# A graph network's score bound on one core: source lists on a count of their own, four weight staging buffers, zero rows one transfer at a time on ScalarE's queue

### Which function is being tuned?

```python
h = jnp.einsum('ni,hio->hno', x, W)                       # H = 8 heads
attn_src = jnp.einsum('hno,ho->hn', h, a_src[..., 0])
attn_dst = jnp.einsum('hno,ho->hn', h, a_dst[..., 0])
edge_attn = leaky_relu(attn_src[:, src] + attn_dst[:, dst], negative_slope=0.2)
edge_attn_exp = jnp.exp(edge_attn - jnp.max(edge_attn))   # the greatest score
attn_sum = jax.ops.segment_sum(edge_attn_exp.T, dst, num_segments=N)
attn_norm = edge_attn_exp / (attn_sum[dst].T + 1e-10)
out = jax.ops.segment_sum((attn_norm[..., None] * h[:, src]).transpose(1, 0, 2), dst, num_segments=N)
...
h = relu(_bn(einsum('bfd,edh->bfeh', x, W1) + b1, g1, be1, m1, v1))   # first expert layer: weights W1, W2, Wo
h = relu(_bn(einsum('bfeh,ehk->bfek', h, W2) + b2, g2, be2, m2, v2))
y = einsum('bfeh,ehd->bfed', h, Wo) + bo
```

### Which lines change?

Three things are regrouped in `bounds`, and one is moved out of it. The source list gets a semaphore of its own (`src_in`), so that GpSimd's gathers wait for it alone; the next window's lists are fetched once the last part's matmuls and gathers are done (`free`), ahead of that part's last VectorE operations. The weights go through four staging buffers in place of two, with four loads ahead, and eight blocks instead of four are split before the first window. The zero rows are issued by ScalarE after its last weight block, each after the one before has landed, where SyncE issued all nine after its last window. The node numbers (`node_i`) and the triangular matrix (`tri`) are made by GpSimd in `prepare`.

```diff
--- before.py
+++ after.py
@@ -128,6 +128,8 @@
...
                 k["over_row"] = sbuf(early, "over_row", [1, P])
+                k["node_i"] = sbuf(early, "node_i0", [P, NT], I32)
+                k["tri"] = sbuf(early, "tri0", [P, P])
                 k["listed"] = sbuf(early, "listed", [1, P + 1], I32)
...
@@ -178,7 +180,7 @@
...
     reduced, written, spread, dve, tiles_ok = map(s_, ("reduced", "written", "spread", "dve", "tiles_ok"))
-    listed, span_ok = map(s_, ("listed", "span_ok"))
+    listed, span_ok, later = map(s_, ("listed", "span_ok", "later"))
     fetched = [sem(ctx, f"p_fetched{i}", pool_dma=True) for i in range(2)]
...
@@ -196,6 +198,12 @@
...
             gp.memset(k["zeros"][:, :], 0.0).then_inc(consts, 1)
+            gp.iota(k["node_i"][:, :], [[P, NT]], base=0, channel_multiplier=1).then_inc(later, 1)
+            gp.memset(k["tri"][:, :], 1.0).then_inc(later, 1)
+            gp.wait_ge(later, 2)
+            gp.affine_select(out=k["tri"][:, :], in_=k["tri"][:, :], compare_op=ALU.is_gt, fill=0.0,
+                             base=0, pattern=[[1, P]], channel_multiplier=-1).then_inc(later, 1)
+            gp.wait_ge(later, 3)
 
...
@@ -576,16 +584,15 @@
...
     mhalf = sbuf(ctx, "mhalf3", [P, NB])
-    W_full = [sbuf(ctx, f"mW_full{i}", [P, 2, KB, D]) for i in range(2)]
+    W_full = [sbuf(ctx, f"mW_full{i}", [P, 2, KB, D]) for i in range(4)]
     bb = sbuf(ctx, "b_bb", [P, NT, H])
...
     blank = sbuf(ctx, "b_blank", [P, NA])
-    node_i = sbuf(ctx, "b_node_i", [P, NT], I32)
+    node_i, tri = k["node_i"], k["tri"]
     node = sbuf(ctx, "b_node", [P, NT])
-    tri = sbuf(ctx, "b_tri", [P, P])
     ones = sbuf(ctx, "b_ones", [P, P])
...
@@ -620,17 +627,18 @@
...
     u_ok, u_T, ut_ok, row_T, na_ok, an_ok = map(s_, ("u_ok", "u_T", "ut_ok", "row_T", "na_ok", "an_ok"))
+    src_in, free = map(s_, ("src_in", "free"))
     zm_ok, zm_T, m_ok, m_all, cdiff, cexp = map(s_, ("zm_ok", "zm_T", "m_ok", "m_all", "cdiff", "cexp"))
...
     staged, ST_ok, z_ps, z_dv, z_done, dv, passed = map(s_, ("staged", "ST_ok", "z_ps", "z_dv", "z_done", "dv", "passed"))
-    W_stage = [s_(f"W_stage{i}") for i in range(2)]
+    W_stage = [s_(f"W_stage{i}") for i in range(4)]
     W_high, W_low = map(s_, ("W_high", "W_low"))
...
     def staged_w(n):
-        return W_full[n % 2][:, :, :, :]
+        return W_full[n % 4][:, :, :, :]
 
...
@@ -671,14 +679,14 @@
...
             def window(r, n, w):
-                sp.wait_ge(z_done, r * THIRDS + THIRDS)
+                sp.wait_ge(free, r + 1)
                 hold(sp, passed)
...
                 at = sp.snap(edge, min_val=0, max_val=EROWS * P - WT * P)
-                sp.dma_start(src[:, :], scratch["src_p"][bass.ds(at, WT * P)].rearrange("(p c) -> p c", c=WT)).then_inc(staged, 16)
+                sp.dma_start(src[:, :], scratch["src_p"][bass.ds(at, WT * P)].rearrange("(p c) -> p c", c=WT)).then_inc(src_in, 16)
                 sp.dma_start(dstb[:, :], scratch["dst_p"][bass.ds(at, WT * P)].rearrange("(x c) -> x c", x=1)
...
@@ -687,11 +695,6 @@
...
             rest()
-            sp.wait_ge(blank_ok, 1)
-            for g in range(9):
-                sp.dma_start(scratch["over"][g * 11 * P:(g + 1) * 11 * P, :].rearrange("(t p) f -> p t f", p=P),
-                             blank[:, :].rearrange("p (x f) -> p x f", x=1).to_broadcast([P, 11, NA])).then_inc(blanked, 16)
-            sp.wait_ge(blanked, 16 * 9)
             sp.wait_ge(pp_out, 16)
...
@@ -699,11 +702,6 @@
...
             gp.memset(ones[:, :], 1.0).then_inc(const, 1)
-            gp.memset(tri[:, :], 1.0).then_inc(const, 1)
-            gp.iota(node_i[:, :], [[P, NT]], base=0, channel_multiplier=1).then_inc(const, 1)
-            gp.wait_ge(const, 4)
-            gp.affine_select(out=tri[:, :], in_=tri[:, :], compare_op=ALU.is_gt, fill=0.0,
-                             base=0, pattern=[[1, P]], channel_multiplier=-1).then_inc(const, 1)
             for i in range(2):
...
@@ -711,7 +709,7 @@
...
             def window(r, n, w):
-                gp.wait_ge(staged, r * 32 + 32)
+                gp.wait_ge(src_in, r * 16 + 16)
                 hold(gp, passed)
...
@@ -734,11 +732,11 @@
...
             v.sem_inc(z_done, THIRDS)
+            v.sem_inc(free, 1)
             step(nc.vector.tensor_tensor(bb[:, :, :], AD, A, ADD))
...
             nc.vector.memset(an[:, :, H:H + 1], 1.0).then_inc(an_ok, 1)
-            v.wait_ge(const, 5)
             nc.vector.tensor_copy(node[:, :], node_i[:, :]).then_inc(an_ok, 1)
...
@@ -765,7 +763,7 @@
...
             def window(r, n, w):
-                v.wait_ge(staged, r * 32 + 32)
+                v.wait_ge(staged, r * 16 + 16)
                 hold(v, passed)
...
@@ -781,6 +779,8 @@
...
                     hold(v, passed)
+                    if t == THIRDS - 1:
+                        v.sem_inc(free, 1)
                     ad = ps_z[t % 2][:, 0:TT * 16].rearrange("p (t c) -> p t c", t=TT)
...
@@ -837,7 +837,7 @@
...
             make_list(0, k["listed"])
-            for n in range(4):
+            for n in range(8):
                 lower(n)
...
@@ -845,7 +845,7 @@
...
             make_list(1, blist)
-            for n in range(4, len(stages)):
+            for n in range(8, len(stages)):
                 lower(n)
...
@@ -865,7 +865,7 @@
...
                 nc.tensor.transpose(ps_b[i][:, 0:5 * NB], bn_rows[i][:, :], k["ident"][0:5 * NB, 0:5 * NB]).then_inc(bn_T, 1)
-            pe.wait_ge(const, 5)
+            pe.wait_ge(const, 2)
 
...
@@ -906,20 +906,25 @@
...
                     s.dma_start(staged_w(n)[:, j, :, :], a["L0_ffn_" + name][e + j, :, :].rearrange("(k p) f -> p k f", p=P))\
-                        .then_inc(W_stage[n % 2], 16)
-            load(0)
-            load(1)
+                        .then_inc(W_stage[n % 4], 16)
+            for n in range(4):
+                load(n)
             s.wait_ge(exps_in, 3)
...
             for n in range(len(stages)):
-                s.wait_ge(W_stage[n % 2], 32 * (n // 2 + 1))
+                s.wait_ge(W_stage[n % 4], 32 * (n // 4 + 1))
                 nc.scalar.copy(stages[n][0].at(*stage_part(n))[0], staged_w(n)).then_inc(W_high, 1)
-                if n + 2 < len(stages):
-                    s.wait_ge(W_low, n + 1)
-                    load(n + 2)
+                if 0 < n < len(stages) - 3:
+                    s.wait_ge(W_low, n)
+                    load(n + 3)
+            s.wait_ge(blank_ok, 1)
+            for g in range(9):
+                s.dma_start(scratch["over"][g * 11 * P:(g + 1) * 11 * P, :].rearrange("(t p) f -> p t f", p=P),
+                            blank[:, :].rearrange("p (x f) -> p x f", x=1).to_broadcast([P, 11, NA])).then_inc(blanked, 16)
+                s.wait_ge(blanked, 16 * (g + 1))
             s.wait_ge(cdiff, 1)
...
```

### What did one profiled run look like?

The page is one execution under the profiler, slowest core; times in us unless marked ns, Lnnn a source line. Parts: engine busy times, 40 slices in busy tenths (PEclk is TensorE's granted clock), DMA queues, the critical chain, the costliest instruction groups (busy, mean ns, idle before and its releaser), DMA issues. The chain is left out here.

```text
span 7834.9 us, 121635 instructions
## 1 busy us (share of the span) xinstructions
PE 5293.8 (68%) x32110; PEld 4723.3 (60%) x32111; DVE 4431.8 (57%) x11425; ACT 1815.4 (23%) x4248; POOL 4123.8 (53%) x4038
## 2 busy tenths in 40 slices
PE   5259988888988888988974444444444444444787
PEld 4248888888888878888863333333333333333787
DVE  6348777777777777777753333333333333333666
ACT  3103333333333333333330000000000000000554
POOL 1456555555556556556516565555556555564111
PEclk9569999999999999999996676676777766776899
DMA  7545444444444445444413333333333333332321
GB/s 211 137 120 138 125 124 127 122 127 132 125 130 131 124 123 135 128 128 133 134 54 99 95 97 96 96 97 95 94 93 95 88 86 86 88 92 70 103 83 47
DMA packets 655380, 863.67 MB, mean 110 GB/s; under 512 B 284046, under 2 KB 463712, under 8 KB 654322
## 3 DMA queue, kind: packets, MB, share of 16 engines
q0 software_dynamic: 183296, 501.40, 23.4%
q1 hardware_dynamic: 440572, 320.89, 15.0%
q10 hardware_dynamic: 31094, 35.88, 1.4%
HBM read 714.85 MB, written 155.09 MB: 111 GB/s over the span
## 5 line engine op out<-in xcount | busy, mean ns | idle before, releaser
L1257 POOL DMA_INDIRECT m_ring<-tab_a,m_src x1764 | 1969.7, 1117 | 1417.2 <-DMA m_dstb<-dst_p 856.3
L1862 POOL DMA_INDIRECT eb_rows<-tab_b,eb_src x1568 | 1543.9, 985 | 483.1 <-issue 477.4
L2033 PE MATMUL eb_acc<-eb_rows,eb_S 128*128 128x257 f32 x3528 | 1104.0, 464 | 333.6 <-DMA eb_rows<-tab_b,eb_src 176.8
L2033 PEld LDWEIGHTS eb_acc<-eb_rows,eb_S 128*128 128x128 f32 x3528 | 788.4, 234 | 524.9 <-issue 395.1
L1551 PE MATMUL m_acc<-m_V,m_S 128*128 128x264 f32 x3528 | 894.4, 400 | 16.7 <-issue 16.2
L2070 PE MATMUL r_ps_c<-roh,tri 128*128 128x8 bf16 x98 | 16.3, 167 | 1196.9 <-issue 689.9
L2070 PEld LDWEIGHTS r_ps_c<-roh,tri 128*128 128x128 bf16 x98 | 10.2, 104 | 1219.0 <-issue 1219.0
L1551 PEld LDWEIGHTS m_acc<-m_V,m_S 128*128 128x128 f32 x3528 | 667.4, 198 | 125.9 <-issue 30.1
L538 DVE TENSOR_TENSOR mh_low<-mh_full,mh_high 128x512 fp32r<-128x512 f32 x784 | 542.6, 692 | 310.8 <-ACT mh_full L1676 236.6
L1676 ACT ACTIVATE mh_high<-m_ps,bn_b,bn_s 128x256 fp32r<-128x256 f32 x784 | 441.4, 563 | 1113.4 <-PE m_ps L550 652.5
L1970 DVE TENSOR_TENSOR rlg<-r_ps_l,rgb 128x8 f32<-128x8 f32 x98 | 16.4, 167 | 1152.6 <-remote 1065.2
(11 more groups left out here) (348 smaller groups left out, 11641.0 us busy)
## 6 DMA issues: line engine op xcount, KB each, us to landing
m_dstb<-dst_p SPq DMA_DIRECT2D x196, 320.0 KB
m_dstb<-dst_p SPq DMA_DIRECT2D x196, 256.0 KB
buf<-fill SPq DMA_DIRECT2D x49, 771.0 KB
m_ring<-tab_a,m_src POOLq DMA_INDIRECT x1764
eb_rows<-tab_b,eb_src POOLq DMA_INDIRECT x1568
xw_stage<-in_L_ffn_w_dram ACTq DMA_DIRECT2D x16, 1024.0 KB
over<-b_blank SPq DMA_DIRECT2D x9, 1452.0 KB
mOV<-over SPq DMA_DIRECT2D x49, 264.0 KB
```

Source lines behind the costliest of these rows:

```text
L1257: gp.indirect_dma_start(out=ring[:, j, :], out_offset=None, in_=scratch["tab_a"], in_offset=bass.IndirectOffsetOnAxis(ap=src[:, j:j + 1], ...
L1862: gp.indirect_dma_start(out=rows_[par][:, to, 0:D], out_offset=None, in_=scratch["tab_b"], in_offset=bass.IndirectOffsetOnAxis(ap=index[:, ...
L2033: return nc.tensor.matmul(ps_acc[par][:, 0:NR], S[par][:, j, :], rows_[par][:, j, :], start=start, stop=False)
```

### How long did it take before?

| | us |
|---|---|
| time before, median of three | 7816.65 (7810.61 to 7827.29) |
| the profiled execution's own time | 7836.64 |
| its span in the trace | 7834.9 |
| `bounds` within the span, from its first to its last busy instruction | 217.09 to 393.53 |
| the first instruction of `overflow` that counts as busy | 403.15 |
| windows of `bounds`: the source lists' fetches are issued at | 231.53, 279.20, 318.36, 352.57 |
| busy share of the whole span: TensorE, VectorE, GpSimd, ScalarE | 68%, 57%, 53%, 23% |

### Did it help?

About level: a run takes 0.40% more time than it did.

The kernel after takes 7849.88 us (median of 35; 7818.1 to 7890.98), the kernel before beside it 7823.78 us (median of 35; 7785.92 to 7849.92). The ratio is 1.0040, 95% interval 1.0028 to 1.0052: slower by 0.4%, where 0.33% less was forecast. The profiled execution after took 7851.10 us; its span is 7849.4 us.

A forecast was written before the change was run, and what follows sets the result against it. The search was taken as one serial stretch, its windows bound by GpSimd's 18 gathers and the lists' fetch, its end by the zero rows. 6 + 18 + 5 + 3 - 4 = 28 us, taken as 26: 7791 us, range 7778 to 7805.

The forecast's parts named there:

- Start of the phase: Start of the search in `bounds`: with both constants made earlier, GpSimd's chain and the first gather come about 6 us sooner.
- a doubt: GpSimd's idle 8.21 us may be a code load that moves to the power; then 16 to 19 us stay.
- Windows: List fetch to first gather in `bounds`: 4 to 5 us off each of three windows, 0.9 more, some 3 lost; about 18.
- 3 more in the last: Last window of `bounds`: 3 us off, because the zero rows' transfers no longer crowd its transfers.
- crowding by the zero rows: Second and third windows of `bounds`: 3 to 5 us given back for the zero rows' transfers running beside them.
- about 3 us: Windows of `bounds`: time left from list issue to first gather when waiting for the source list alone.
- End: End of `bounds`: SyncE waited 10.5 us for the zero rows; landing under the windows, they take 5 us off.
- The sum: Whole search phase: 6 + 18 + 5 + 3 - 4 = 28 us, taken as 26 for the idle-time doubt.
- what it loses shows in full: The search phase acts as one serial stretch, so all time it loses shows in the kernel's time.
- the other side: Code load moves behind the batch norm's wait, zero rows slow lists and gathers, later phases drift: 7822 us; slower 0.03.

### Why was the prediction wrong?

**The main cause of the measured outcome.** The change adds three instructions to VectorE's program in the search. They move the code behind it, and `attend_mix`, a loop of 440 VectorE instructions that is fetched anew in each of its 22 passes, then fetches one 8.2 KB packet more in nearly every pass (163 packets in all before, 184 after) and runs slower, 3572.8 us instead of 3517.4 between its first and last load of the zero rows. With these three instructions alone, counting on a semaphore that nobody reads, the kernel before became slower by 0.31% (ratio 1.0031, 1.0011 to 1.0052). With the whole change and 125 further VectorE instructions at the start, which put the later code 128 on and back to the old place within a packet, the packets went back to 164 and the kernel was faster than before by 0.30% (0.9970, 0.9952 to 0.9989). With the three taken out and SyncE waiting as before, it was faster by 0.21% (0.9979, 0.9964 to 0.9993). The change as it stands is slower by 0.40% (1.0040, 1.0028 to 1.0052).

**Start of the phase: forecast 6 us, right.** GpSimd's making of the node numbers no longer holds up the choice of the first tile. The first gather came 6.9 us sooner from the phase's start, the end of the first window 5.7 us sooner. The forecast had been lowered from 28 to 26 us for a doubt: that GpSimd's 8.21 us of idle time would only move to its next slow operation, the power, and cost time there. It cost nothing. GpSimd's next operation waited 10.30 us for VectorE's `bn_cols`, and an idle time of its own could lie hidden under that; whether one did is not shown.

**Windows: forecast 18 us, and 3 more in the last, less 4 for crowding by the zero rows; measured 14.1.** From one list's issue to the next it is 39.2 us before and 35.3 after, then 34.2 and 30.2 (rounded), and from the last issue to VectorE's end 41.0 and 33.7; together 15.3, less 1.2 that the list of tiles took longer. The term that was too small is the crowding. With the zero rows put back at the phase's end and the rest of the change kept, the windows took 29.5, 29.4 and 36.7 us, and the first gather came 2.5 to 2.7 us after the list's issue, as the forecast's "about 3 us" had it: against before that is 18.8 us, where 18 was forecast. Beside the rows the second and third windows lost 6.1 us of it, where 4 was given back, and the last gained 3.0 as forecast. The rows began sooner than forecast, at 258 instead of 280 us, and fell on the second window most, where the source list took 5.9 us to land instead of 1.7. So moving the rows gave the search 5.1 us with the rest of the change in place, and with nothing else changed 1.2 us.

**End: forecast 5 us off the phase's wait for the zero rows, right.** From VectorE's last operation to the next phase it is 9.6 us before and 4.2 after, 5.4 us less, since the zero rows landed under the windows.

**The sum: right for the phase, wrong for the kernel.** These stretches gave 25.2 us (186.1 to 160.9) where 26 was forecast. The step that failed is the unspoken one behind "what it loses shows in full": that phases whose code was not touched keep their time. The sum put their cost at nothing, without a reason. `attend_mix` went from 3517.4 to 3572.8 us. The forecast's sentence on the other side had the later phases "drift", with no mechanism, and gave a slower kernel a chance of 0.03. No row of the search shows the cost, but the ground for it could be read. VectorE's whole program, each loop counted once, is some 3,200 instructions. At the 8.2 KB for 130 instructions that the loop shows this is an estimated 0.2 MB, but 1.34 MB came over its instruction queue: a loop is fetched again and again, and the diff moves it.

**What was ruled out.** The zero rows on ScalarE's queue: put back on SyncE with the rest of the change kept, the kernel was as slow (1.0039, 1.0014 to 1.0063); moved alone, they made no difference that shows (1.0000, 0.9980 to 1.0019). The shift of all later semaphore numbers by five, alone: no slowing shown (1.0010, 0.9990 to 1.0029). A shorter search as such, or the earlier release: the change kept whole with 125 idle instructions was faster than the kernel before. What was not tried is the change as it stands on the second chip, or with its code moved back on the first.

**What stays open.** The size. From 1.0040 to 0.9970, on different chips, is 0.70%, some 55 us, and as much as `attend_mix` grew; the three instructions alone gave 0.31%, some 25 us (9 to 42). The way there, too.

VectorE's short waits show no net loss: one grew by 0.35 us a pass and another shrank by as much, and its return from the branch took 2.75 us before and 2.9 after (medians), and on the other chip 2.9 with the three instructions, 2.8 with the 125 more and 3.0 with the release put back. What went with the place of the code in all eight kernels traced is VectorE's wait, at one point of the pass, for the count that TensorE gives with an expert's product: 2.6 to 3.7 us in the old place and 5.4 and 6.0 three on, on the faster chips, and 4.1 and 4.2 against 6.7 on the second. Over 22 passes that is some 55 us, the size of the loss, but the whole pass grew by less (144.8 to 146.8 us against 147.9 and 148.6; 149.2 and 149.6 against 150.3), so waits elsewhere shrank. Why this count comes later is not shown: the traces have the product's last matmul end 3.3 to 4.0 us ahead of VectorE's sum in the old place and 6.0 and 6.3 three on (4.7 and 4.8 against 7.5 on the second chip; medians), so they do not say what held it back.

TensorE's time without a matmul does not tell the kernels apart on the second chip (18.4 us a pass with the three, 18.7 and 18.7 without). Its time at a granted 1.2 GHz does on each: 15.6 to 17.9 us a pass against 19.0 and 19.8, and 18.9 and 20.2 against 21.2; whether that is cause or effect is open.

Last, the stretch behind `attend_mix` was 17 us shorter in the profile after, and 20 shorter with the zero rows put back; the three kernels of the second chip show no such thing (3117, 3112 and 3117 us for `mean_route`'s list fetches, first to last), and it was not pursued.

### What carries over to other kernels?

When a long loop takes turns among engines, count the instruction packets of the page before and after a change: a few instructions added far ahead of the loop can cost more than the change gains. If a phase that was not touched becomes slower, pad the engine's program in an idle place by the number that brings the loop back to where it lay, before giving the change up. Test the padding against the kernel before on the same chip. A forecast made from one phase should give the untouched rest of the kernel a range of its own, here 0.3 to 0.7%. And large transfers that are moved beside short chains of small ones are not free: here the crowding took about half of what the vanished wait gave (5.1 of 10.1 us), and alone most of it (4.6 of 5.7 us).

### What did the runs show of the hardware that was not expected?

- VectorE's loop of 440 instructions is not kept: five packets of 8.2 KB were fetched in each pass of about 146 us, and mostly six with the loop three instructions on. The Trainium skill, "Runtime: NRT & Kernel Launch", section "Instruction fetch mechanics", has a branch whose target is outside the two pages at hand wait for a fetch; the trace agrees: after the branch a packet of VectorE's queue begins 1.0 us later, and the next instruction comes after 2.8 us (median). The same section gives refills of 16 KiB; the q8 rows agree with that (4.18 MB / 255 = 16.4 KB), but the queue that feeds VectorE moved 8.2 KB a packet, and here the measurement decides.
- The source list, 9 KB, landed in 1.6 to 2.0 us before. Beside one zero-row transfer of 1452 KB at a time it took up to 5.9 us.
